# An embedding kernel's prologue: other staging places, another order of table splits, stores and weight loads

### What does this kernel compute?

```python
# ids (2048, 26); 26 tables of 1000, 1250, 12500 or 125000 rows x 128, float32
e = jnp.stack([tbl_f[ids[:, f]] for f in range(26)], axis=1)         # (2048, 26, 128)
combined = jnp.concatenate([dense[:, None, :], e], axis=1)           # (2048, 27, 128)
inter = jnp.einsum('bfd,bgd->bfg', combined, combined)[:, IU0, IU1]  # 351 pairs, upper triangle
h = jnp.concatenate([dense, inter, dense], axis=1)                   # (2048, 607)
h = jnp.maximum(h @ W_top1 + b_top1, 0.0)                            # 512
h = jnp.maximum(h @ W_top2 + b_top2, 0.0)                            # 256
y = h @ W_top3
```

### Which lines change?

The ten tables get ten staging places: two in the second half of `cold_rows`, six in `x_cols`, and one in each buffer that the weights are staged in. So `x_cols` is free once table 7 is split, and table loads wait for nothing; GpSimd waits for the split of tables 0 and 1 before it gathers into the second half of `cold_rows`. Three couples and the dense column are stored, and the first gathered rows turned and stored, before the last couple is read; that one is read table by table, and its two halves are stored by ScalarE and VectorE. The weights are loaded after the tables, the dense one first, each once its staging place is free; the third is split within tile 0. VectorE makes the first five pieces of one-hots before the first split.

```diff
@@ constants and staging places
-FIRST_X_PS = [X_PS[0], X_PS[1], slice(2, 4), slice(4, 6), X_PS[0]]
+FIRST_X_PS = [X_PS[0], X_PS[1], slice(2, 4), slice(4, 6), X_PS[1]]
-STAGES = 6
+X_STAGES = range(2, 8)
-        staged = [x_cols[0:HOT_ROWS, (t % STAGES) * table_size:(t % STAGES + 1) * table_size] for t in range(len(HOT))]
+        late_rows = cold_rows[0:HOT_ROWS, 1].rearrange("p s d -> p (s d)")
+        staged = [late_rows[:, t * table_size:(t + 1) * table_size] for t in range(2)]
+        staged += [x_cols[0:HOT_ROWS, t * table_size:(t + 1) * table_size] for t in range(len(X_STAGES))]
+        staged += [pairs_or_weighed[0:HOT_ROWS, 0:table_size], gram_or_hidden[0:HOT_ROWS, 0:table_size]]
@@ SyncE, the loads
             def load_table(t):
-                if t >= STAGES:
-                    sp.wait_ge(lo_ready, t - STAGES + 1)
...
-            load_hot_ids_of(0, 2, slice(0, 2))
-            load_table(0)
-            load_table(1)
-            load_hot_ids_of(0, 0, slice(2, EARLY_TABLES))
+            for a in range(COUPLES):
+                load_hot_ids_of(0, 2 + a, slice(2 * a, 2 * a + 2))
+                load_table(2 * a)
+                load_table(2 * a + 1)
+            load_dense(0)
             sp.dma_start(index[:, 1:SUPERS, :], ids[:, 1:SUPERS, :]).then_inc(ids_loaded[1], 16)
-            for t in range(2, STAGES):
-                load_table(t)
-            load_hot_ids(0, 1)
-            for t in range(STAGES, len(HOT)):
-                load_table(t)
-            load_dense(0)
             for dst, src in ((w3_sb[:, :], w_3), (bias_1[:, :], b1), (bias_2[:, :], b2)):
                 sp.dma_start(dst, src).then_inc(small_weights_loaded, 16)
-            sp.dma_start(w2_staged, w_2).then_inc(weights_staged[0], 16)
+            load_next_hot_ids(1, 0)
+
+            sp.wait_ge(lo_ready, len(HOT) - 1)
+            sp.dma_start(wd_staged, w_dense).then_inc(weights_staged[0], 16)
+            sp.wait_ge(lo_ready, len(HOT))
             sp.dma_start(wp_staged, w_pairs).then_inc(weights_staged[1], 16)
+            load_next_hot_ids(1, 1)
+
+            sp.wait_ge(weights_lo, 1)
+            sp.dma_start(w2_staged, w_2).then_inc(weights_staged[2], 16)
@@ GpSimd, the gathers
+                    if i == 0 and h == 1:
+
+                        pool.wait_ge(lo_ready, 2)
@@ helpers
+        def table_store(t):
+
+            at = 1 + COLD_SLOTS + t
+            return (x[:, :, at:at + 1].rearrange("d b r -> d (b r)"),
+                    ps[:, couple_banks(COUPLES - 1, True), 0:SUPER][:, t % 2, :])
...
-        weights = ((w2_staged, w2_hi, w2_lo), (wp_staged, wp_hi, wp_lo), (wd_staged[:, 0, :], wd_hi, wd_lo))
+        weights = ((wd_staged[:, 0, :], wd_hi, wd_lo), (wp_staged, wp_hi, wp_lo), (w2_staged, w2_hi, w2_lo))
@@ ScalarE
+            def split_table(t):
+                act.wait_ge(table_loaded[t], 2 * 16)
+                act.activation(hot_hi[:, t].rearrange("p c d -> p (c d)"), staged[t], ACT.Copy).then_inc(hi_ready, 1)
+
+            def store_half(t):
+                act.wait_ge(last_tables_read, 1)
+                act.activation(*table_store(t), ACT.Copy).then_inc(hot_stored, 1)
...
                 store_cold(i, 1, last)
+                if first:
+                    split_high(2)
...
-            for t in range(len(HOT)):
-                act.wait_ge(table_loaded[t], 2 * 16)
-                act.activation(hot_hi[:, t].rearrange("p c d -> p (c d)"), staged[t], ACT.Copy).then_inc(hi_ready, 1)
-
-            act.wait_ge(lo_ready, len(HOT))
+            for t in range(X_STAGES[-1] + 1):
+                split_table(t)
+
+            act.wait_ge(lo_ready, X_STAGES[-1] + 1)
+            store_hot(0, 2, True)
+            store_hot(0, 3, True)
+            store_hot(0, 1, True)
             place_dense(0)
-            for a in range(COUPLES - 1):
-                store_hot(0, a, True)
+            split_table(X_STAGES[-1] + 1)
+            store_cold(0, 0, False)
+            split_table(len(HOT) - 1)
+            store_hot(0, 0, True)
+            store_half(len(HOT) - 2)
             split_high(0)
             split_high(1)
-            store_hot(0, COUPLES - 1, True)
-            store_cold(0, 0, False)
-            split_high(2)
@@ VectorE, tile 0 and the prologue
                 onehots(5, 6)
+                if first:
+
+                    dve.wait_ge(weights_lo, 2)
                 turn_gram(0)
...
                 turn_gram(1)
+                if first:
+                    split_low_weights(2)
+
+                    dve.wait_ge(weights_lo, len(weights))
                 place(parts_of(last)[-1])
...
-            for a in range(COUPLES):
+            make_onehot(0, True, 0, 1, 2, 3, 4)
+            split_low(0)
+            split_low(1)
+            for a in range(1, COUPLES - 1):
+                g = a * PIECES_OF_COUPLE + 1
+                make_onehot(0, True, g, g + 1)
                 split_low(2 * a)
+                make_onehot(0, True, g + 2, g + 3)
                 split_low(2 * a + 1)
-                make_onehot(0, True, *range(a * PIECES_OF_COUPLE, (a + 1) * PIECES_OF_COUPLE))
+            make_onehot(0, True, 17, 18, 19)
+            split_low(len(HOT) - 2)
+
+            dve.wait_ge(lo_ready, X_STAGES[-1] + 1)
+            store_cold_bank(0, 1)
+            split_low(len(HOT) - 1)
+            store_cold_bank(0, 3)
+            make_onehot(1, False, 0)
+            dve.wait_ge(hot_read, PIECES)
+            dve.tensor_copy(*table_store(len(HOT) - 1)).then_inc(last_table_stored, 1)
+            make_onehot(1, False, 1, 2, 3)
+            dve.wait_ge(weights_staged[0], 16)
+            dve.tensor_tensor(wd_staged[:, 0, :], wd_staged[:, 0, :], wd_staged[:, 1, :],
+                              ALU.add).then_inc(wd_summed, 1)
             split_low_weights(0)
             split_low_weights(1)
-            make_onehot(1, False, 0, 1, 2, 3)
-            dve.wait_ge(lo_ready, len(HOT))
-            store_cold(0, 0, False)
-            dve.wait_ge(weights_staged[2], 16)
-            dve.tensor_tensor(wd_staged[:, 0, :], wd_staged[:, 0, :], wd_staged[:, 1, :],
-                              ALU.add).then_inc(wd_summed, 1)
-            split_low_weights(2)
@@ TensorE
+            def read_last_couple():
+
+                pe.wait_ge(hot_stored, 3)
+                pe.wait_ge(onehot_ready, PIECES)
+                for t in range(len(HOT) - 2, len(HOT)):
+                    pe.wait_ge(lo_ready, t + 1)
+                    o = ps[:, couple_banks(COUPLES - 1, True), 0:SUPER][:, t % 2, :]
+                    for g in range(PIECES - PIECES_OF_COUPLE, PIECES):
+                        for e in range(PIECE_CHUNKS):
+                            c = g % PIECES_OF_COUPLE * PIECE_CHUNKS + e
+                            for part in (hot_hi, hot_lo):
+                                done = pe.matmul(o, part[:, t, c, :], onehot[:, g % RING, e, t % 2, :],
+                                                 start=c == 0 and part is hot_hi,
+                                                 stop=c == HOT_CHUNKS - 1 and part is hot_lo)
...
-            read_hot(0, True, *range(PIECES))
-            pe.wait_ge(hot_stored, 4)
+            read_hot(0, True, *range(PIECES - PIECES_OF_COUPLE))
+
+            pe.wait_ge(hot_stored, 2)
             turn_cold(0, 0, False)
+            read_last_couple()
             supertile(0, True, False)
```

More of the change, by code:

```diff
@@ L142, in build @@
         dense_placed = sem("dense_placed")
-        hot_ids_loaded = [sem("early_hot_ids_loaded"), sem("late_hot_ids_loaded"), sem("first_hot_ids_loaded")]
+        hot_ids_loaded = [sem("early_hot_ids_loaded"), sem("late_hot_ids_loaded")]
+        hot_ids_loaded += [sem(f"first_hot_ids_loaded_{a}") for a in range(COUPLES)]
         table_loaded = [sem(f"table_loaded_{t}") for t in range(len(HOT))]
@@ L158, in build @@
         hot_stored = sem("hot_stored")
+        last_tables_read, last_table_stored = sem("last_tables_read"), sem("last_table_stored")
         cold_turned = sem("cold_turned")
@@ L189, in load_hot_ids_of, with load_next_hot_ids @@
                 sp.dma_start(hot_index[:, ts, :].rearrange("p t b -> p (t b)"), src).then_inc(hot_ids_loaded[part], 16)
+            def load_next_hot_ids(n, part):
+                sp.wait_ge(onehot_ready, (n - 1) * PIECES + (EARLY_PIECES, PIECES)[part])
+                load_hot_ids(n, part)
             def load_table(t):
-                if t >= STAGES:
-                    sp.wait_ge(lo_ready, t - STAGES + 1)
                 rows = tables[HOT[t]].rearrange("(p c) d -> p (c d)", c=HOT_CHUNKS)
@@ L198, in _ @@
             sp.dma_start(index[:, 0, :], ids[:, 0, :]).then_inc(ids_loaded[0], 16)
-            load_hot_ids_of(0, 2, slice(0, 2))
-            load_table(0)
-            load_table(1)
-            load_hot_ids_of(0, 0, slice(2, EARLY_TABLES))
-            sp.dma_start(index[:, 1:SUPERS, :], ids[:, 1:SUPERS, :]).then_inc(ids_loaded[1], 16)
-            for t in range(2, STAGES):
```

(54 more changed lines are left out.)

### What did one profiled run look like?

How to read it: one execution, slowest core, us unless ns; L and a number is a source line. 1 busy time by engine, 2 the same in 40 slices (tenths; PEclk the granted TensorE clock), 3 DMA queues, 4 the chain that set the end, 5 groups by cost and what they waited for, 6 DMA issues and landing times.

```text
span 376.6 us, 14460 instructions
## 1 busy us (share of the span) xinstructions
PE 330.5 (88%) x6288; PEld 317.3 (84%) x6288; DVE 264.3 (70%) x581; ACT 146.5 (39%) x310; POOL 262.3 (70%) x263
## 2 busy tenths in 40 slices
PE   0568758899898999999999999999999999997685
PEld 0558658799788999899889998999889989996584
DVE  1799787568667678668768786867766877772434
ACT  2324842433325344432345342535344234433322
POOL 6778777775677757777777777777777777777000
PEclk9998896999989999999999999999999999999888
DMA  6999632132213222143213232413223321111000
GB/s 184 272 257 271 211 106 67 52 134 97 54 52 118 73 91 63 49 136 109 63 49 132 62 102 60 131 50 104 65 58 128 104 63 50 49 55 51 17 3 1
DMA packets 14639, 35.72 MB, mean 95 GB/s; under 512 B 5567, under 2 KB 6719, under 8 KB 14614
## 3 DMA queue, kind: packets, MB, share of 16 engines
q0 software_dynamic: 8192, 16.79, 16.3%
q1 hardware_dynamic: 6422, 18.57, 16.2%
HBM read 35.33 MB, written 0.01 MB: 94 GB/s over the span
## 4 chain that ended last, share of the span: by engine, by line
PE 79%; DMA 7%; issue 6%; ACT 4%; DVE 3%; SPq 1%; DVEq 0%; ACTq 0%
PE ps L541 37%; PE ps L591 14%; PE ps L576 7%; DMA x_cols<-tbl_dram 7%; PE ps L548 6%; PE ps L553 6%; PE ps L549 6%; PE ps L625 2%; DVE onehot L423 1%; ACT x_cols L309 1%; ACT x_cols L314 1%; PE ps L671 1%; DVE hot_lo L396 1%; ACT hot_hi L375 1%; DVE gram_or_hidden L479 0%
## 5 line engine op out<-in xcount | busy, mean ns | idle before, releaser
L252 POOL DMA_INDIRECT cold_rows<-tbl_dram,index x256 | 261.5, 1021 | 86.4 <-issue 76.5
L541 PE MATMUL ps<-onehot,hot_hi 125*128 125x256 f32 x640 | 166.1, 296 | 21.4 <-DVE onehot L423 18.5
L541 PE MATMUL ps<-onehot,hot_lo 125*128 125x256 f32 x640 | 162.0, 290 | 0.0
L423 DVE TENSOR_SCALAR onehot<-hot_index,row_number 125x512 fp32r<-125x512 int32 x320 | 148.2, 505 | 11.9 <-PE ps L541 5.7
L541 PEld LDWEIGHTS ps<-onehot,hot_hi 125*128 125x128 f32 x640 | 127.1, 199 | 23.0 <-issue 14.3
L541 PEld LDWEIGHTS ps<-onehot,hot_lo 125*128 125x128 f32 x640 | 127.3, 199 | 0.0
L591 PE MATMUL ps<-x_cols 128*26 128x26 f32 x4096 | 54.5, 193 | 20.1 <-issue 13.0
L591 PEld LDWEIGHTS ps<-x_cols 128*26 128x26 f32 x4096 | 45.1, 104 | 30.1 <-issue 25.6
L309 ACT ACTIVATE x_cols<-ps 128x512 f32<-128x512 f32 x40 | 49.0, 1243 | 36.6 <-PE ps L541 36.6
L314 ACT ACTIVATE x_cols<-ps 128x512 f32<-128x512 f32 x32 | 37.3, 1266 | 48.0 <-PE ps L576 48.0
L440 DVE STREAM_TRANSPOSE gram_or_hidden<-ps 128x832 f32<-128x832 f32 x16 | 16.8, 1050 | 42.0 <-PE ps L591 42.0
(11 more groups left out here) (49 smaller groups left out, 281.3 us busy)
## 6 DMA issues: line engine op xcount, KB each, us to landing
hot_index<-hot_ids_dram SPq DMA_DIRECT2D x7, 768.0 KB, 4.6
hot_index<-hot_ids_dram SPq DMA_DIRECT2D x9, 512.0 KB, 4.0
x_cols<-tbl_dram SPq DMA_DIRECT2D x10, 448.0 KB
cold_rows<-tbl_dram,index POOLq DMA_INDIRECT x256, 2.5
dense_rows<-dense_dram SPq DMA_DIRECT2D x8, 128.0 KB
gram_or_hidden<-w_pairs_dram SPq DMA_DIRECT2D x1, 702.0 KB
x_cols<-tbl_dram SPq DMA_DIRECT2D x10, 52.0 KB
pairs_or_weighed<-w_dram SPq DMA_DIRECT2D x1, 512.0 KB, 15.4
```

Of the source, the lines that this page charges most:

```text
L252: pool.indirect_dma_start(cold_rows[:, h, slot, :], None, tables[COLD[slot]], bass.IndirectOffsetOnAxis(ap=index[:, i, at:at + 1], axis=0) ...
L423: done = dve.tensor_scalar(onehot[:, g % RING, e].rearrange("p t b -> p (t b)"), both, row_number[0:HOT_ROWS, c:c + 1], None, ALU.is_equal)
L541: done = pe.matmul(o, part[:, 2 * a + t, c, :], onehot[:, g % RING, e, t, :], start=c == 0 and part is hot_hi, stop=c == HOT_CHUNKS - 1 an ...
```

### How fast was the old version?

| | before |
|---|---|
| median of 3 runs, us | 380.59 (378.32 to 380.66) |
| profiled execution, its own time, us | 378.4 |
| its span, us | 376.6 |
| mean granted TensorE clock | 0.964 |
| busy us: TensorE, VectorE, ScalarE, GpSimd | 330.5, 264.3, 146.5, 262.3 |

### Faster or slower?

Change in run time: +1.9%.

The changed kernel took 386.04 us (median of 4 runs, 385.26 to 389.47), where the kernel before took 379.76 us in the same measurement: a ratio of 1.0186, with a 95% interval of 1.0113 to 1.026. It is slower, by 6.3 us between the medians and by about 7 us by the ratio. Each ratio in this document is taken of fast runs alone, so it can differ a little from the quotient of two medians. In the profiled executions (385.26 us after) the span is 383.4 us, 6.8 us longer than before.

The account below looks back on a forecast made before the run. It took the prologue before TensorE's first product of rows (54.16 us) as the bound: a start about 9 us earlier, less 2 us given back, gains 7, giving 373.5 us, range 370.8 to 377.5.

Parts of the forecast that it names:

- The low split of table 7, said to come 1.5 us earlier: Prologue: ScalarE's stores start at this split, 33.0 us before, perhaps 1.5 earlier as 0.37 MB less is queued ahead.
- ScalarE then does three stores in a row: Prologue: three stores (3.1 us), dense column, two splits and a cold store follow 31.5; first product moves about 9 us earlier.
- Some is given back in tile 0, 2 us: Tile 0: late weights' sum and low splits on VectorE precede one-hots and first transpose; 2 us taken back, leaving 7.
- end of the products, 49.7: Tile 0: products were to end near 49.7 us, with the transpose near 54, where it was 59.63 before.
- The weights arrive late and VectorE's splits hold tile 0, 379.5 us: Strongest way to end not faster: tile 0 held 6 us more, giving 379.5; within 1% got 0.14, slower 0.03.
- GpSimd must follow, and its waits of 8.7 us cap the gain near 9: Whole span: GpSimd's last gather ends at 349.25; an earlier TensorE removes its 8.7 us of waits, capping the gain near 9.

### Why was the prediction wrong?

The prediction was 373.5 us (370.8 to 377.5), faster by about 7 us; 386.04 us were measured, slower by 6 to 7. "Products" are TensorE's products of rows in tile 0, which come in two halves, "the transpose" is VectorE's first one of them, "the pairs" are what TensorE turns next for the dense layers. A kernel "with both orders put back" is the changed one with VectorE's old order of splits and one-hots and with ScalarE's last two high splits ahead of its stores, as they were.

**The main cause.** The change makes VectorE build one-hots of a couple of tables between and ahead of the low splits of that couple. A one-hot piece needs a free place in a ring of five, freed when TensorE has read the piece five before it, from the couple before. The fifth piece, now made first, also needs ids that came at 11.2 us, so that TensorE's first matmul ran at 14.7 in place of 13.3. So VectorE waited for TensorE (9.1 us in the first 60) with the split behind it in its queue, and then TensorE waited for the split (23.1 us, where it had waited 18.5 for one-hots); reading one couple and preparing the next no longer overlapped. Table 7's low split ended at 38.6 us in place of 33.0, though its data came no later. With VectorE's old order put back alone, the changed kernel took 379.5 us where the kernel before took 378.9; with the new order alone put into the kernel before, that took 387.7. The two together show this cause from both sides. How the loss divides between the fifth piece and the one-hots between the splits, no run shows. In the trace, the split of table 7, whose input was ready at 31.5, started at 37.4, behind one-hots that waited. The Trainium skill (Trainium Architecture — The Big Picture, Inside one NeuronCore) says that each engine has its own instruction stream and that engines synchronize only through semaphores. The trace agrees: the one-hot that started at 32.14 had stood for 1.32 us until TensorE had read a piece.

At the first product this order cost 6.5 us: it started at 56.9 us in the changed kernel, at 50.4 with the old order put back, and at 54.2 before the change. So the rest of the change did gain 3.7 us there (50.43 against 54.16), and these were lost again behind it, as is told below for the kernel with both orders put back.

**The low split of table 7, said to come 1.5 us earlier: the step that failed.** The prediction let the stores start at this split, 33.0 us before and 31.5 after the change. It dated this split by the arrival of the table, and left out VectorE's new order, which stood in the diff. The table was split high 0.3 us earlier, not 1.5, and split low 5.6 us later. With the old order back it ended at 32.5.

**ScalarE then does three stores in a row.** This was to bring the first product 9 us forward, and it failed too. The store of couple 3 (tables 6 and 7) has to wait until TensorE has read that couple, which starts only after table 7's low split: in the changed kernel one store ran at 38.6 and the next two at 44.3, and table 8's high split came at 46.7. But moving the last two high splits ahead of the stores alone gained nothing that can be measured (386.7 us), since VectorE reached table 8 no sooner than 46.6. With both orders put back the three stores did run in a row, but from 37.05 us, behind the high split of table 9, and not from 31.5, and the products started at 49.4, 4.8 us ahead of the kernel before, about half of the 9 us that the sum gave.

**Some is given back in tile 0, 2 us: the place was right, the size too small.** The weights' sum and low splits stand on VectorE between the products and their transpose. Before the change the transpose began 0.2 us after the first half's products had ended (59.4, 59.6), in the changed kernel 2.7 us after (62.3, 65.0), and with both orders put back 3.2 us after (54.5, 57.7). The prediction's own times also say more than 2 us: they moved the start by 9 and the transpose only by 5.6 (59.63 to 54), and a gain of 7 does not follow from that. Its end of the products, 49.7, is a little early too: 45 and the 5.3 us that they took before give 50.3.

With both orders put back, the chain of waits shows where the gain at the start went: 4.8 us at the first product, 4.9 at the end of the first half's products, 1.9 at the transpose, 1.8 at the start of the 40 one-hot matmuls ahead of the pairs, and nothing at the pairs (76.5, 76.1 before), for these 40 ran at a lower clock and took 7.18 us in place of 4.99. So this kernel came out even (378.2 against 378.9 us) and not 7 us faster.

With the weight work taken off VectorE as well (ScalarE then writes plain copies as low parts, and the sum is left out), it took 374.6 us in place of 378.2. But its transpose began only 0.4 us earlier, since TensorE now paused longer among the products, and the 40 matmuls, now at the full clock, gave 2.2 us of the 3.2 that the pairs gained. The same edit in the changed kernel gave 382.6 us in place of 386.0, a gain that is not clear of noise. So the trace shows VectorE's weight work holding the transpose for about 3 us; how much of the gain in total time is that delay, and how much is where the low clock happened to fall, these runs do not separate.

**The weights arrive late and VectorE's splits hold tile 0, 379.5 us.** This was the prediction's own strongest way to end not faster. It named the queue but blamed the loads, and it did not have the low splits of the tables in it. The loads were no part of it in the changed kernel: VectorE's sum followed its one-hots at 57.63 without any idle time between, and ScalarE's high splits of both weights followed it without a wait for a load.

**GpSimd must follow, and its waits of 8.7 us cap the gain near 9.** Not tested by the change, since its waits for TensorE grew to 14.5 us. In the fastest of the kernels run, the one with both orders put back and the weight work off VectorE, they were down to 0.9 us, so hardly any are left to remove. Yet its last gather ended at 345.4 where it had ended at 349.3, 3.9 us earlier and not 7.8: the 256 gathers themselves were busy for 265.1 us and not 261.5 (before the change too they are the costliest single group of the page). So a cap by this engine would stand nearer to 4 us than to 9. That it held the end back in that kernel is not shown, for TensorE never waited for a gathered row there behind the prologue. It did in the changed kernel with only the two last high splits ahead of the stores (386.7 us): by 1.4 us, after GpSimd itself had waited 16.8 us for TensorE, and 15% of that kernel's chain of waits is GpSimd's gathers.

### What carries over to other kernels?

When work is reordered on an engine that takes it in order, look for each moved instruction at what it waits for, and then at who waits for what stands behind it: a producer that needs a free place from its consumer must not stand ahead of the very thing that this consumer waits for. Date a step by its engine's queue, not by the arrival of its data. And when one order is changed together with many other things, put that order alone into the old kernel: here that run (387.7 us against 378.9) tested the cause directly.

### What did the runs show of the hardware?

**A pause among the products that no wait names.** TensorE works the first half of tile 0 as 256 small products. In every one of the eight kernels it stood still once after 154 of them, and the profile puts this down to "issue". The pause lasted 1.19 us before the change and 1.93 us after it, 0.97 to 1.81 us in four others, and 3.68 and 3.73 us in the two kernels whose weights are copied by ScalarE. The chain of waits of the kernel before, and then of the one with both orders put back and no weight work on VectorE (a few of the products are not counted in the chain):

```profile
56.71 1.19 issue
57.90 1.53 PE ps L591 x98
```

```profile
51.62 3.73 issue
55.34 1.55 PE ps L647 x100
```

The traces also hold the packets of the DMA queue that the page calls "instruction". In each kernel one of them, of 16 KB, ended shortly ahead of the moment at which TensorE went on (us):

| kernel | first product | packet, start and end | TensorE goes on |
|---|---|---|---|
| before the change | 54.2 | 55.6, 56.5 | 57.9 |
| after it | 56.9 | 58.5, 59.7 | 61.3 |
| after, weight work off VectorE | 56.6 | 59.5, 60.7 | 62.3 |
| both orders put back, weight work off VectorE | 49.5 | 52.6, 53.7 | 55.3 |

Over all eight kernels TensorE went on 1.4 to 1.7 us after the packet's end, whether the pause was 1 us or 3.7. The long pauses are those in which the packet started 3 us after the first product, and not 0.9 to 1.6. So the pause looks like a wait for instructions. The profile names no such wait, and no run changed the packets or the traffic alone, so this is not shown. Nor does the traffic alone tell the length: the two long pauses began while the DMA engines moved 318 to 321 GB/s, but in the changed kernel they moved 270 to 307 GB/s in the two microseconds before the packet, and the pause was 1.9 us.

**A low clock behind an idle stretch can look like a loss, and here it is none in sum.** In the changed kernel TensorE was busy for only 6.0 of the 10 us from 70 to 80, and the granted clock in that stretch was 0.67 on average (0.50 from 74 to 78 us, the lower of its two levels, 1.2 GHz); the 40 one-hot matmuls that started at 76.68 took 6.58 us. In the kernel before, with 1.00 granted there (2.4 GHz), the same 40 took 4.99 us. The windows of 70 to 80 us, kernel after and then before (stretch, length, busy us of TensorE, its weight loads, VectorE, ScalarE and GpSimd with their instructions, granted clock, DMA share, GB/s):

```profile
70.00:80.00 10.00, 6.02 (x192) 5.52 (x180) 3.94 (x16) 2.79 (x12) 7.59 (x8) 0.67 0.22 57
```

```profile
70.00:80.00 10.00, 9.17 (x91) 9.13 (x91) 8.30 (x27) 5.76 (x21) 7.71 (x8) 1.00 0.40 133
```

It is tempting to book these 1.6 us as a part of the 6.8 that the span grew. But the kernel before had its low stretch earlier: TensorE idled from 51.15 to 54.16, the granted clock was 0.50 to 0.52 from 56 to 62 us, and 8 one-hot matmuls took a little longer there than 16 did behind the transpose in the changed kernel. The chain of waits, kernel before and then after:

```profile
59.43 2.01 PE ps L541 x8
```

```profile
67.23 1.92 PE ps L590 x16
```

The windows of 60 to 70 us, kernel before and then after, have the clock the other way round:

```profile
60.00:70.00 10.00, 9.09 (x279) 8.43 (x279) 5.72 (x9) 2.46 (x2) 7.66 (x8) 0.85 0.21 56
```

```profile
60.00:70.00 10.00, 6.93 (x245) 6.49 (x247) 9.40 (x16) 3.96 (x5) 8.01 (x7) 1.00 0.37 113
```

From 50 to 90 us the mean granted clock was 0.91 in both, so between these two the clock only moved its toll. With VectorE's order alone put back it was 0.83, and the 40 matmuls took 7.59 us: there the clock did cost more than before the change. The Trainium skill (TensorE: Matmul & The Clock Gate, What's actually happening) gives 1.2 GHz as the level after idleness and 2.4 GHz as the busy one; the trace agrees, with 0.50 and 1.00 granted.
